# A chain of oscillator, FFN, attention and experts on one core: each product with V streams three copies of V's columns

## What was changed

Each matmul of `values` streams its columns of V three times: the moving operand becomes a broadcast view of three copies, and the output becomes the first 99 columns of the query tile's 128 (seen as 3 x 33). Copy 0 goes where the only copy went before. Copies 1 and 2 go to columns 33 to 98, which nothing reads. The number of instructions, their order and their semaphores stay. Nothing else is changed.

```diff
         AHEAD = 8
+        COPIES = 3
...
-                    out = Ops[h % 2][:, qt]
+                    out = Ops[h % 2][:, qt, 0:COPIES * VW].rearrange("p (x v) -> p x v", x=COPIES)
                     for kc in range(DC):
-                        pe.matmul(out[:, 0:VW], PT[:, h % 2, 0, kc, qt * P:(qt + 1) * P], V[:, b, kc, h],
+                        pe.matmul(out, PT[:, h % 2, 0, kc, qt * P:(qt + 1) * P],
+                                  V[:, b, kc, h].unsqueeze(1).to_broadcast([P, COPIES, VW]),
                                   start=(kc == 0), stop=False, skip_group_check=True)
                     for kc in range(DC):
-                        last = pe.matmul(out[:, DH:VW], PT[:, h % 2, 1, kc, qt * P:(qt + 1) * P], V[:, b, kc, h, DH:VW],
+                        last = pe.matmul(out[:, :, DH:VW], PT[:, h % 2, 1, kc, qt * P:(qt + 1) * P],
+                                         V[:, b, kc, h, DH:VW].unsqueeze(1).to_broadcast([P, COPIES, VW - DH]),
                                          start=False, stop=(kc == DC - 1), skip_group_check=True)
```

## The computation

```python
x = x + _L0_ffn_ref(_L0_cond_ref(cond, cond, x, coupling, bias), W1, W2, W3)   # 256 oscillator steps, then FFN
x = x + _L1_ffn_ref(_L1_cond_ref(x, cond, Wq, Wk, Wv, b), router_w, gate, up, down)  # attention, then 8 experts
```

```python
att = jnp.einsum('bhqd,bhkd->bhqk', Q, K) * (1.0 / math.sqrt(Dh)) + b[0]
att = att * m + (1.0 - m) * NEG_INF
att = jax.nn.softmax(att, axis=-1)
y = jnp.einsum('bhqk,bhkd->bhqd', att, V)
```

## Baseline

| | |
|---|---|
| median of 3 runs | 3174.29 us (3158.02 to 3213.94) |
| the profiled execution | 3180.47 us |
| its span, first to last instruction | 3178.8 us |
| mean granted TensorE clock over the span | 0.882 |
| PE busy | 2693.4 us (85%) |
| VectorE busy | 2549.3 us (80%) |
| ScalarE busy | 1240.1 us (39%) |
| GpSimd busy | 1350.6 us (42%) |
| L1031, the transposes | 2048 matmuls, busy 421.5 us |
| L1021, the scores | 512 matmuls, busy 243.7 us |
| L1111, VectorE | 512 instructions, busy 341.4 us |
| L1081, ScalarE | 512 instructions, busy 361.6 us |

### One profiled run, no edit

The page is one execution under the profiler, slowest core; times in us unless marked ns, Lnnn a source line. Parts: engine busy times, 40 slices in busy tenths (PEclk is TensorE's granted clock), DMA queues, the critical chain, the costliest instruction groups (busy, mean ns, idle before and its releaser), DMA issues. The chain is left out here.

```text
span 3178.8 us, 116365 instructions
## 1 busy us (share of the span) xinstructions
PE 2693.4 (85%) x41104; PEld 1859.3 (58%) x41104; DVE 2549.3 (80%) x11914; ACT 1240.1 (39%) x4102; POOL 1350.6 (42%) x3951
## 2 busy tenths in 40 slices
PE   4478888888888888888887788899998995999999
PEld 4356666666666666666665455566665662444444
DVE  7989999999999999999994698877788776544545
ACT  3343333333333333333333587766677660000000
POOL 6845566666565665555552233322333226000000
PEclk6599999999999999999998898855568557999999
DMA  4100000000000000000003411011111101000000
GB/s 177 51 6 10 3 10 10 10 10 7 7 10 10 10 10 4 10 10 10 10 3 127 126 45 43 17 45 32 29 31 45 32 1 67 0 27 26 0 26 13
DMA packets 43922, 88.98 MB, mean 28 GB/s; under 512 B 7168, under 2 KB 23808, under 8 KB 41600
## 3 DMA queue, kind: packets, MB, share of 16 engines
q1 hardware_dynamic: 36336, 63.11, 6.2%
q10 hardware_dynamic: 4752, 10.49, 0.9%
q0 software_dynamic: 2304, 8.39, 0.8%
HBM read 65.18 MB, written 16.78 MB: 26 GB/s over the span
## 5 line engine op out<-in xcount | busy, mean ns | idle before, releaser
L228 PE MATMUL rest<-Tl,CW 128*128 128x56 f16 x16384 | 618.5, 190 | 317.2 <-DVE Tl L494 317.0
L228 PEld LDWEIGHTS rest<-Tl,CW 128*128 128x128 f16 x16384 | 503.1, 97 | 564.2 <-DVE Tl L494 560.2
L347 ACT ACTIVATE Tf<-X 128x32 f32<-128x32 f32 x768 | 176.0, 229 | 781.4 <-DVE X L538 781.4
L1031 PE MATMUL Tps<-idS,Pr 128*128 128x128 f32 x2048 | 421.5, 373 | 52.0 <-ACT Pr L1081 41.9
L1111 DVE CUSTOM_DVE_ANT_0 negL<-Lps,negC 128x512 f32<-128x512 f32 x512 | 341.4, 685 | 140.5 <-PE Lps L1021 133.4
L1031 PEld LDWEIGHTS Tps<-idS,Pr 128*128 128x128 f32 x2048 | 336.1, 193 | 165.3 <-DVE PT L1131 99.8
L1088 ACT ACTIVATE PT<-Tps 128x512 f16<-128x512 f32 x512 | 300.4, 595 | 215.8 <-PE Tps L1031 215.6
L1081 ACT ACTIVATE Pr<-negL,nM 128x512 f32<-128x512 f32 x512 | 361.6, 721 | 21.2 <-DVE nM L1111 17.3
L1131 DVE TENSOR_TENSOR PT<-Tps,PT 128x512 f16<-128x512 f32 x512 | 348.2, 680 | 20.1 <-ACT PT L1088 14.9
L625 POOL TENSOR_TENSOR G<-X,Dr 128x32 f32<-128x32 f32 x768 | 205.8, 268 | 301.9 <-DVE X L499 274.2
L1021 PE MATMUL Lps<-KR,QR 64*128 64x512 f16 x512 | 243.7, 510 | 40.6 <-issue 20.3
(11 more groups left out here) (133 smaller groups left out, 5240.0 us busy)
## 6 DMA issues: line engine op xcount, KB each, us to landing
stage<-w_up SPq DMA_DIRECT2D x8, 1024.0 KB, 4.8
qk<-qkp ACTq DMA_DIRECT2D x32, 256.0 KB, 2.4
QR<-qk SPq DMA_DIRECT2D x128, 64.0 KB, 2.2
KR<-qk SPq DMA_DIRECT2D x128, 64.0 KB, 3.1
wstage<-moe_up POOLq DMA_DIRECT2D x16, 512.0 KB, 5.5
W2m<-w_down SPq DMA_DIRECT2D x1, 4096.0 KB, 13.4
stage<-x_tb SPq DMA_DIRECT2D x16, 256.0 KB, 2.6
x<-stage SPq DMA_DIRECT2D x16, 256.0 KB, 2.1
```

What stands on the lines that cost most here:

```text
L228: last = pe.matmul(rest[:, m], CW[:, 0, k, m * P:(m + 1) * P], Tl[:, k:k + 1, :].to_broadcast([P, REP, B]), start=(m == 0 and k == 0), sto ...
L1031: last = pe.transpose(Tps[kc][:, qt * P:(qt + 1) * P], Pr[:, h % 2, qt, kc * P:(kc + 1) * P], idS[:])
```

## Expected

PE's clock level was taken to set the heads' time: ScalarE bounds at full clock, PE at half. Gains of 80 us (six groups with a turn) and 20 (last group) took 3180 to 3080 us; range 3060 to 3120.

## Timing with the edit

Change in run time: -2.9%.

The changed kernel takes 3073.5 us (median; 3071.7 to 3074.1) where the kernel before took 3173.8 (3158.0 to 3213.9). The ratio is 0.9713, with a 95% interval of 0.9657 to 0.9769; it isn't the quotient of the two medians (0.968), as slow executions of the kernel before are left out of it. The profiled execution has a span of 3070.0 us against 3178.8, and a mean granted clock of 0.956 against 0.882.

A forecast was written before the change was run, and what follows sets the result against it.

The forecast's parts named there:

- What bounds a head at each clock: Heads stage: ScalarE's last exponential releases PE at full clock, 5.39 us a head; PE bounds at half clock, 6.82 us.
- The price at full clock: Block with V: grows by 0.2 us a head (bounds 0 and 0.4), covered by PE's 1.04 us wait for ScalarE.
- The price at half clock: Block with V: 82 ns per 99-column matmul, 42 per 51-column; +1.0 us a head, all on the path.
- What the clock does: Heads: with 2,400 columns for V instead of 800, PE's clock holds at full except around turns of the loop.
- the thin stretch: Part of a head before the clock falls: block with V (800 columns in 0.90 us), two scores, PE's 1.04 us idleness.
- The sign: Profile after, heads: granted clock 0.95 or more in every group would show the prediction right.
- The rival by which transposes don't count as busy: Heads: clock doesn't follow the columns, as the Trainium skill's transpose rule suggests; 3256 us, slower; chance 5%.
- The turn: Loop over the batch, six turns: PE idles 3.53 us; 5.0 us each with half-clock time, groups of 91.2 us.
- The sum: Heads by group: six with a turn gain 80 us, the first 0, the last 20; together 100 us.
- the falls: Heads: PE's clock dropping to half, placed behind the block with V and the idleness; about 1.0 us each.

The follow-up runs named there:

- the wide matmuls in the wait and in the other place: Kernel before plus 16 unread 95-column matmuls a head: after the second score, where PE waits for ScalarE, 3088.6 us; after transposes 1 instead, 3183.4 us.
- the written-out kernel: Changed kernel with the 128 heads written out, no loop over the batches: 3034.2 us, ratio 0.950.
- the repeat: Changed kernel, unaltered, run once more beside the written-out one: 3077.5 us, ratio 0.963.

## Looking back

### Why the prediction was right

The forecast was 3080 us in a range of 3060 to 3120; it is 3073.5. Point by point:

- *What bounds a head at each clock.* It held. At full clock ScalarE releases PE, before and after (5.39 us in both), and in the groups that run at half clock with one copy PE is busy all the time but for the turn (109.25 of 112.6 us, and 109.10 of 109.10 without a turn).
- *The price at full clock.* The step said 41 ns for 99 columns and 0.2 us for the block, hidden. Four wide and four narrow take 0.19 and 0.11 us (1906.32, 1906.51, 1906.62), so 47 and 27 ns; the block grew by 0.36 us. That is near the upper bound of 0.4, as a matmul of 99 columns costs more than its share of one of 128. It is hidden, as said: the wait shrank and the head's length stayed. The sum had put the block at 0.2, and nothing hung on that. The 81 ns for a pair of weight load and matmul of 128 columns, which the Trainium skill gives ("TensorE: Matmul & The Clock Gate", "Back-to-back issue gap"), would have made the block 2.6 us; it is 1.26.
- *The price at half clock.* Forecast 82 ns for a wide one; the first four after a turn take 0.32 us (1970.38 to 1970.70), 80 ns. It was hardly ever paid, as PE was hardly ever at half clock there.
- *What the clock does.* The clock held, and the wide matmuls in the wait and in the other place show that the reason was the right one: the thin stretch. The sign asked for 0.95 or more in every group; two of the eight are at 0.94, through their turns. The rival by which transposes don't count as busy is not borne out: the written-out kernel, in whose heads transposes fill some 40% of the time (16 at about 128 ns of 5.25 us), ran at 1.00 throughout. By itself this doesn't rule it out, as the other matmuls may have been enough.
- *The turn.* Forecast 5.0 us each and groups of 91.2; they took 90.5 to 91.8, so 4.3 to 5.6 over 16 x 5.39 = 86.2. In the repeat they took 90.6 to 92.3.
- *The sum.* The six groups with a turn gained 627.4 - 546.2 = 81.2 us (forecast 80), the last 95.5 - 76.3 = 19.2 (forecast 20), the first 87.2 - 83.8 = 3.4 (forecast 0; I had used 5.39 us for it, and batch 0 runs at 5.24). The rest of the difference of the two profiles is 5 us ahead of the heads, where no line differs: in the repeat, with the same code, the first group began at 1811.8, within 1.4 us of the kernel before. The medians differ by 100.3 us, just the 100 of the sum; that it agrees so closely is luck, as the profiles differ by 108.8.

What the prediction had not seen is that two effects made up the 520 us at half clock. It took the falls and the sticking for one. About half of the gain can be had by ending the sticking alone (48 us by eight useless narrow matmuls), and nearly all by 528 columns a head. The step "what the clock does" gave the right result for three copies, but it would have said too little for such small changes. It had also read only one fall; that all stand behind the thin stretch the later traces show.
